# Rewriting everything behind the last context batch as one block, with some loads in smaller parts

### What is the reference?

```python
def ffn0(hs, Wq, bq, gamma, beta, key0, key1, down, up):       # H = 8, QD = 64
    q = (hs @ Wq + bq).reshape(B, S, H, QD)
    q = (q - q.mean((0, 1, 2))) / sqrt(q.var((0, 1, 2)) + 1e-5) * gamma + beta
    q0, q1 = l2norm(q[..., :32]), l2norm(q[..., 32:])
    s0, s1 = q0 @ l2norm(key0).T, q1 @ l2norm(key1).T
    # the 4 largest of each, all 16 sums, softmax -> w; idx = 32 * i0 + i1
    eh = gelu(einsum('bshkd,bsd->bshk', down[idx], hs))
    return einsum('bshko,bshk->bso', up[idx], eh * w)

x = x + tanh(g_xattn[0]) * xattn0(layernorm(x), ctx)   # 16 heads of 16, then W1, relu, W2
x = x + tanh(g_ffn[0]) * ffn0(layernorm(x), ...)       # batch norm over all 16 batches
x = x + tanh(g_xattn[1]) * xattn1(layernorm(x), ctx)   # 8 heads of 64
x = x + tanh(g_ffn[1]) * sum_e(layernorm(x) @ w1[e] @ w2[e])
```

### What does the change do?

`STEPS` ends at B - 1, and the three blocks become one: each engine's program runs on from the last step. The tail of batch 15, the statistics, the fourteen tiles of own keys and values (`OWN`, seven for each own row), the key scores and what follows are put in a new order. The Gram matrix now covers batches 0 to 14; batch 15 enters the statistics through its own projection, with the negated column sum as a 101st column (`xTe`). Row 1's down product moves into step B - 1 and its query projection to just before its key scores. The product of Gram matrix and Wqf is made transposed, in four tiles, with a transposed copy of the weights that is loaded as `wqfT`; this adds one load of 512 KB in two parts, and the sums over weighted squares go from TensorE to VectorE. Batches 13, 14 and 15 of the expert products are late ones; before, 14 and 15 were.

The loads of Wqf (two parts), of x[4:8] (two parts), of W2, of the down weights and of the weights of the second layer have new places. Early in the kernel 14 `keep_warm` matmuls are added. The up, query and output weights are loaded once the transposed scores of batch 15 are done. Temporary tiles share the space of tiles that are no longer used.

```diff
-        TAIL = ["nat", "oT", "hT", "y", "gram"]
-
-        OWN_AT = {B - 3: 0, B - 2: 1}
-        OWN_TAIL = TAIL[:4] + ["x2T", "down", "qf", "gram"]
+        TAIL = [["nat", "oT", "hT", "y", "gram"] for t in range(B)]
+        TAIL[B - 3] = ["nat", "oT", "hT", "y", "x2T", "down", "qf", "gram"]
+        TAIL[B - 2] = ["nat", "oT", "hT", "y"]
+        TAIL[B - 1] = ["nat", "oT", "x2T", "qf"]
 
...
-        HOSTS = [b for b in range(B + 1) if b not in (0, 6, 11)]
+        HOSTS = [b for b in range(B) if b not in (0, 6, 11)]
         LATE = range(len(HOSTS), B)
...
+        OWN = [(i, kind, n) for i in range(NB) for kind, count in (("K", 4), ("V", 3)) for n in range(count)]
+        OWN_BANK = [3, 4, 0, 3, 4, 0, 1, 2, 0, 1, 2, 0, 1, 2]
...
-                sp.dma_start(w2s[:], W2.rearrange("(k p) n -> p k n", p=128)).then_inc(mlp_loaded, 16)
-                sp.dma_start(xs[:, 4:8, :], x[4:8].rearrange("b s d -> s b d")).then_inc(rest_loaded, 16)
                 sp.dma_start(bqfs[:], bqf).then_inc(mlp_loaded, 16)
                 load_key_stacks(1)
+                sp.dma_start(w2s[:], W2.rearrange("(k p) n -> p k n", p=128)).then_inc(second_loaded, 16)
                 load_query_stacks(1)
+                sp.dma_start(xs[:, 4:6, :], x[4:6].rearrange("b s d -> s b d")).then_inc(x_pairs[0], 16)
                 sp.wait_ge(wparts_ready, 5)
...
+                    if b == 1:
+                        sp.dma_start(xs[:, 6:8, :], x[6:8].rearrange("b s d -> s b d")).then_inc(x_pairs[1], 16)
...
-                    if b == 9:
-                        sp.dma_start(wqf[:], Wqf.rearrange("(k p) n -> p k n", p=128)).then_inc(own_loaded, 16)
+                    if b in (12, 13):
+                        if b == 12:
+                            sp.wait_ge(wparts_ready, 13)
+                        k = 2 * (b - 12)
+                        sp.dma_start(wqfTs[:, k:k + 2, :], wqfT[128 * k:128 * k + 256, :].rearrange("(k p) n -> p k n", p=128)).then_inc(wqfT_loaded, 16)
+                    if b in (9, 10):
+                        k = b - 9
+                        sp.dma_start(wqf[:, k, :], Wqf[128 * k:128 * k + 128, :]).then_inc(own_loaded, 16)
+                    if b == 12:
                         sp.dma_start(downs[:], downT.rearrange("(k p) n -> p k n", p=128)).then_inc(own_loaded, 16)
...
+                for h in range(2):
+                    sp.wait_ge(st_full[h], stb(2, B - 1) + 1)
+                for w, source in ((ups, up), (wq1, Wq1), (wo1, Wo1)):
+                    sp.dma_start(w[:], source.rearrange("(k p) n -> p k n", p=128)).then_inc(weights_loaded, 16)
+                sp.wait_ge(late_loaded, 8 * 16)
+                sp.wait_ge(late_full, 1)
                 load_experts(LATE[-1])
...
+                act.wait_ge(o_full, B)
+                nc.scalar.activation(oTp[:], bank(6, 4, S), ACT.Copy).then_inc(o_free, 1)
+                act.wait_ge(tail_full, tail("oT", B - 1) + 1)
+                for k in range(2):
+                    last = nc.scalar.activation(oT[:, k, :], bank(7, 2, S)[:, k, :], ACT.Identity, bias=bvs[:, k:k + 1])
+                last.then_inc(tail_free, 1)
+                drain_own(0)
+                for k in range(4):
+                    act.wait_ge(h_part, k // 2 + 1)
+                    nc.scalar.activation(hT[:, k, :], bank(7 - 4 * (k // 2), 2, S)[:, k % 2, :], ACT.Relu, bias=b1s[:, k:k + 1]).then_inc(h_relu, 1)
+                act.wait_ge(down_free, 2)
+                nc.scalar.activation(hidden[:], hidden[:], ACT.Gelu).then_inc(gelu_done, 1)
...
+                act.wait_ge(tail_full, tail("x2T", B - 1) + 1)
+                nc.scalar.activation(xTe[:, :, 0:S], bank(7, 2, S), ACT.Copy, scale=0.5).then_inc(tail_free, 1)
+                act.wait_ge(tail_free, tail("qf", B - 1) + 1)
+                nc.scalar.activation(qsq15, bank(7, 4, S + 1)[:, :, 0:S], ACT.Square).then_inc(squared, 1)
+                drain_own(1, 2, 3)
+                for i in range(2):
+                    act.wait_ge(stack_loaded[i], STACKS * (B // 2))
+                act.wait_ge(qaffine, 1)
+                nc.scalar.activation(qn[:, 0], qall[:, :, 0:S], ACT.Identity, scale=qscale, bias=qshift).then_inc(qn_ready[0], 1)
+                drain_own(4, 5)
...
+                split_hi(act, B + 1, ctx_loaded, ctx_hi)
+                act.wait_ge(own_q_full, 1)
+                for c in range(4):
+                    last = nc.scalar.activation(qn[:, 1, c, :], bank(3, 4, S)[:, c, :], ACT.Identity, scale=qscale, bias=qbias[:, c:c + 1])
+                last.then_inc(qn_ready[1], 1)
+                act.wait_ge(qn_ready[1], 1)
+                nc.scalar.activation(qsq[:, 1], qn[:, 1], ACT.Square).then_inc(qsq_ready, 1)
+                weigh_exponentials(0)
+                drain_scores(1)
+                drain_own(7, 8, 9, 10, 11, 12, 13)
+                weigh_exponentials(1)
...
+                dve.wait_ge(gram_full, 1)
+                nc.vector.tensor_tensor(gram[:], bank(0, 2, D), gram[:], ALU.add).then_inc(gram_added, 1)
+                divide(B - 1)
...
+                dve.wait_ge(y15_full, 1)
+                dve.wait_ge(biased, B)
+                nc.vector.scalar_tensor_tensor(xs[:, B - 1, :], bank(6, D, parts=S), tgate[0:S, 0:1], xs[:, B - 1, :],
+                                               ALU.mult, ALU.add).then_inc(y15_added, 1)
+                dve.wait_ge(y15_added, 1)
+                norm(B - 1, 1, ln2_stat, ln2_var)
+                dve.wait_ge(wqfT_loaded, 2 * 16)
...
+                def weighted_squares(i):
+
+                    dve.wait_ge(z_full, 2 * i + 2)
+                    then(nc.vector.tensor_tensor(wz[:, 2 * i:2 * i + 2, :], bank(1 + i, 2, D), wqfTs[:, 2 * i:2 * i + 2, :], ALU.mult))
+                    nc.vector.reduce_sum(wzs[:, 2 * i:2 * i + 2], wz[:, 2 * i:2 * i + 2, :], AX.X).then_inc(wz_ready, 1)
+
+                need(dve, xsum_done, B)
+                norm_apply(B - 1, 1, ln2_rstd, xl2_ready)
+                weighted_squares(0)
+                weighted_squares(1)
+                dve.wait_ge(tail_full, tail("qf", B - 1) + 1)
+                nc.vector.reduce_sum(chan, bank(7, 4, S + 1), AX.X).then_inc(tail_free, 1)
...
+                dve.wait_ge(summed, 2)
+                then(nc.vector.reduce_sum(varq, psum[:, 5, 16:20], AX.X))
+                nc.vector.tensor_scalar(varq, varq, EPS, None, ALU.add).then_inc(varq_ready, 1)
+                dve.wait_ge(rstdq_ready, 1)
+                then(nc.vector.tensor_tensor(qscale, rstdq, gam[:], ALU.mult))
+                then(nc.vector.tensor_tensor(mean, mean, qscale, ALU.mult))
+                nc.vector.tensor_tensor(qshift, bet[:], mean, ALU.subtract).then_inc(qaffine, 1)
+                dve.wait_ge(qaffine, 1)
+                nc.vector.tensor_scalar(qbias, bqfs[:], qscale, qshift, ALU.mult, ALU.add).then_inc(qaffine, 1)
...
+                squares(0)
+                square_norms(0)
+                largest(0)
+                mark(0)
+                split_mix(dve, B + 1, ctx_hi, ctx_mix)
+                keep(0)
+                square_norms(1)
+                softmax(0)
+                cross(0)
+                halve(0, 4, 2, 1)
+                weigh(0)
+                largest(1)
+                after_ffn(0)
+                mark(1)
+                keep(1)
+                norm_apply(0, 0, ln3_rstd, xl3_ready)
+                softmax(1)
+                cross(1)
+                halve(1, 4)
+                mask_heads(0)
+                dve.wait_ge(late_full, len(LATE))
+                for mo in range(2):
+                    nc.vector.tensor_tensor(prod[:, mo, :], bank(3 + mo, D), prod[:, mo, :], ALU.add).then_inc(late_added, 1)
+                halve(1, 2, 1)
+                row_maxima(0, 0)
...
+                def own_products(*uses):
+
+                    for n in uses:
+                        i, kind, c = OWN[n]
+                        if n == 0:
+                            pe.wait_ge(wparts_ready, 13)
+                        if kind == "K" and c == 0:
+                            pe.wait_ge(ctx_lo, B + i + 1)
+                            pe.wait_ge(ctx_mix, B + i + 1)
...
+                        for j, (w, part) in enumerate(PASSES):
+                            if kind == "K":
+                                last = nc.tensor.matmul(bank(OWN_BANK[n], MP), wctx[:, w, KEY1.start + 128 * c:KEY1.start + 128 * c + 128],
+                                                        cparts[:, part, :], start=j == 0, stop=j == len(PASSES) - 1)
+                            else:
+                                last = nc.tensor.matmul(bank(OWN_BANK[n], HID, parts=MWIDE), cparts[:, part, chunk[c]], wctx[:, w, VAL1],
+                                                        start=j == 0, stop=j == len(PASSES) - 1)
+                        last.then_inc(own_full, 1)
...
+                keep_warm(3)
                 transpose_x(2)
+                keep_warm(3)
                 queries(2)
```

(167 more changed lines are left out.)

810 lines of the change are left out of this document (327 added, 483 removed).

### Where does the old version spend its time?

How to read it: one execution, slowest core, us unless ns; L and a number is a source line. 1 busy time by engine, 2 the same in 40 slices (tenths; PEclk the granted TensorE clock), 3 DMA queues, 4 the chain that set the end, 5 groups by cost and what they waited for, 6 DMA issues and landing times. The chain is left out here.

```text
span 470.7 us, 10810 instructions; the slowest of 8 cores (465.9 to 470.7 us)
## 1 busy us (share of the span) xinstructions
PE 436.0 (93%) x4237; PEld 375.8 (80%) x4237; DVE 317.7 (67%) x667; ACT 211.9 (45%) x463; POOL 123.6 (26%) x206
## 2 busy tenths in 40 slices
PE   7879799999999999999999999998988989998896
PEld 7768688889888788888988789886867868786685
DVE  4698187877878778787877888768411336996332
ACT  5424245636365473654636466362542132305440
POOL 5334033423223234231432243320110103411000
PEclk9987899999999999999999999999998997989999
DMA  7258796574856756567595644656320050000000
GB/s 180 84 121 217 156 226 173 126 207 118 203 178 151 186 132 162 163 159 186 130 254 161 171 104 101 192 155 171 114 91 0 1 201 2 0 2 0 1 1 17
DMA packets 47808, 58.83 MB, mean 125 GB/s; under 512 B 8894, under 2 KB 42382, under 8 KB 47758
## 3 DMA queue, kind: packets, MB, share of 16 engines
q1 hardware_dynamic: 46926, 57.51, 46.5%
q10 hardware_dynamic: 832, 0.63, 0.6%
HBM read 30.28 MB, written 0.20 MB: 65 GB/s over the span
## 5 line engine op out<-in xcount | busy, mean ns | idle before, releaser
L701 DVE TENSOR_REDUCE mx<-psum 100x4 f32<-100x1444 f32 (+1 forms) x72 | 106.6, 1489 | 18.3 <-PE psum L908 18.2
L547 ACT ACTIVATE prob<-psum 120x800 f32<-120x800 f32 (+1 forms) x96 | 75.4, 845 | 25.6 <-PE psum L929 25.6
L929 PE MATMUL psum<-qstack,kstack 128*122 128x200 f32 x384 | 56.6, 283 | 2.5 <-ACT prob L547 1.6
L974 PE MATMUL psum<-e 128*128 128x256 f32 x224 | 55.9, 394 | 0.0
L929 PEld LDWEIGHTS psum<-qstack,kstack 128*122 128x122 f32 x384 | 48.5, 186 | 6.7 <-ACT prob L547 5.4
L860 PE MATMUL psum<-wctx,cparts 128*122 128x256 f32 (+1 forms) x255 | 46.1, 313 | 1.3 <-POOL cparts L237 1.2
L974 PEld LDWEIGHTS psum<-e 128*128 128x128 f32 x224 | 41.6, 195 | 7.0 <-issue 2.1
L860 PE MATMUL psum<-cparts,wctx 128*128 128x362 f32 x180 | 40.7, 361 | 1.8 <-DVE klo L675 1.8
L947 PE MATMUL psum<-prob,v 120*32 120x100 f32 (+1 forms) x1536 | 36.8, 250 | 2.7 <-issue 2.7
L860 PEld LDWEIGHTS psum<-wctx,cparts 128*122 128x122 f32 x255 | 36.6, 193 | 2.9 <-POOL cparts L237 1.4
L947 PEld LDWEIGHTS psum<-prob,v 120*32 120x32 f32 (+1 forms) x1536 | 33.0, 109 | 5.3 <-issue 3.4
(11 more groups left out here) (230 smaller groups left out, 758.4 us busy)
## 6 DMA issues: line engine op xcount, KB each, us to landing
kstack<-khi SPq DMA_DIRECT2D x128, 90.5 KB, 3.3
e<-in_w1T SPq DMA_DIRECT2D x16, 512.0 KB, 4.2
e<-in_w SPq DMA_DIRECT2D x16, 512.0 KB, 5.9
qstack<-qhi SPq DMA_DIRECT2D x128, 50.0 KB, 2.0
kstack<-klo SPq DMA_DIRECT2D x64, 90.5 KB, 3.3
ctx<-in_ctxT SPq DMA_DIRECT2D x15, 361.0 KB, 4.1
qstack<-qlo SPq DMA_DIRECT2D x64, 50.0 KB, 2.0
xs<-in_x SPq DMA_DIRECT2D x4, 200.0 KB
```

What stands on the lines that cost most here:

```text
L547: nc.scalar.activation(prob[0:MSIZE[mc], mc, 8 * h:8 * h + 8, :].rearrange("p (g j) s -> p g (j s)", g=2), psum[0:MSIZE[mc], 2 * h:2 * h + ...
L701: nc.vector.reduce_max(mx[:, 8 * c + 2 * q + a:8 * c + 2 * (q + heads):2], psum[0:S, q:q + heads, 0:M], AX.X).then_inc(quad_free, 1)
L929: last = nc.tensor.matmul(bank(2 * h + q // 2, 4 * S, parts=MWIDE)[:, 2 * S * (q % 2):2 * S * (q % 2) + 2 * S], kstack[:, b % 2, h, q, chu ...
L974: last = nc.tensor.matmul(bank(bk, D), e1[:, e % 2, k, 128 * mo:128 * mo + 128], e2[:, e % 2, k, :], start=k == 0, stop=k == 3)
```

### What were the times without the change?

| quantity | value |
|---|---|
| median of 3 runs (lowest to highest) | 469.52 us (469.13 to 472.72) |
| profiled execution | 472.39 us |
| span of its slowest core, core 5 | 470.7 us |
| spans of the 8 cores | 465.9 to 470.7 us |
| mean granted clock of TensorE by core | 0.971 to 0.985 of full |
| TensorE busy with matmuls | 436.0 us, 93% |
| TensorE busy with weight loads | 375.8 us |
| VectorE, ScalarE, GpSimd busy | 317.7, 211.9, 123.6 us |
| moved by DMA | 58.83 MB, mean 125 GB/s |

### What happened to the run time?

Change in run time: -3.0%.

The new kernel takes 454.2 us (median of 4 runs, 453.38 to 458.59) against 469.86 us for the kernel before in the same comparison: ratio 0.9695, 95% interval 0.966 to 0.9731, 14.3 us less by the ratio (the plain medians differ by 15.7 us). The profiled execution took 453.5 us; its slowest core, core 4, has a span of 451.8 us.

What follows compares the result with a forecast made beforehand. Behind the last context batch the prediction saw a serial chain, partly padded by TensorE, as the limit, not TensorE's arithmetic. Heads 7.5 us sooner and 2 us early gave 469.5 - 7.5 - 2 = 460 us, range 452 to 466.

Steps and rivals of the forecast that it cites:

- First term: Behind the last context batch: own row 0's key scores start near 380 us instead of 396, 16 us sooner.
- Second term: Key scores to heads: gate product only 10 us sooner, then VectorE's second marking, 2.7 us; heads start about 7.5 us sooner.
- Third term: At 50 to 55 us: W2 and x in smaller, later parts and some fills save 2 us.
- too much padding: Fills between last step and first head delay real work; removing them gains 5 us or more; no chance given.
- the block edges: Edges behind the last step and before key scores held engines back; two meetings cost 4 us or more; no chance given.
- The forecast's way to the other side: VectorE's gate-product wait before second marking gives back 7.5 us, early fills delay work 3 us: 472 us; no separate chance.

### Why was the prediction right in its direction and too small in its size?

The forecast was 460 us in a range of 452 to 466; the new kernel takes 454.2. That it gets faster, and that the place to look is the chain ahead of the first key scores, held. The step from chain to microseconds did not hold in three terms. A chain is here a row of instructions of several engines, each of which waits for the one before.

**The main cause.** Behind the last batch the kernel before has a serial chain that makes the key scores of own row 0 wait: row 1's projections, batch 15's tail with the second layer's tiles in it, and statistics that take batch 15 through the summed Gram matrix. The change shortens it from 44.5 to 21.6 us (last values to first key scores, medians over the cores), and puts the second layer's key and value tiles (five matmuls each) and expert products behind it, where VectorE is busy with its long selection of the top 4. Of the 22.9 us, 7.7 are given back up to the second attention's first head maximum, because that later stretch is now the one with the work in it, and on four of the cores at a lower clock; 15.1 us remain, and the ratio of the timed runs, 0.9695, makes 14.3. With the Gram products alone put back behind batch 15's projection the kernel took 462.8 us, a ratio of 0.9822 and 6.0 us over the new kernel, and the chain was 5.3 us longer; with five tiles alone put back into batch 15's tail 460.87 us, 3.6 us over by the ratio, and the chain was 4.3 us longer; with two points where the engines wait for each other put back 457.8 us, 0.4 us over. With all three back it took 474.16 us. On the two cores whose granted clock did not fall to 0.81 there, that is 10 to 14 us over the new kernel from the last values to the end, so these three together are most of the gain.

**The clock in these figures.** TensorE's granted clock has a part in what was gained and in what was given back, and no run isolated it. In the kernel before, six cores have a mean clock of 0.88 in the chain and take 44.4 to 44.5 us, two have 0.92 and take 42.8 and 42.9; in the new kernel all have 1.00. So 0.04 of clock goes with about 1.6 us of chain, and the 0.12 between 0.88 and 1.00 may hold about 4.8 of the 22.9 us, an estimate by that step. The lower clock came with TensorE's waits: on core 3 it was busy 3.53 of 5 us from 350 to 355 us, and its clock was 0.69 from 355 to 360. So the shorter chain and its clock can hardly be told apart. Behind the key scores it is the other way round. On the four cores of the new kernel that keep 1.00 up to the head maximum, the way from the first key scores takes 34.1 to 34.2 us, 4.8 more than the 29.3 before; on the slowest core, at 0.87, it takes 39.0 us, 9.7 more.

**What the traces show but no run isolated.** The three parts together made the chain 8.9 us longer, out of 22.9. The rest lies in what else left it: in the kernel before row 1's transposes, down product and projection stood between the last values and batch 15's transposes (7.2 us on core 3, now 0.9), the key norms followed the statistics, and an expert product (3.6 us on core 3) and two column-sum products (1.8 and 1.9 us) stood in it. How these divide was not tried.

**First term, key scores 16 us sooner.** The forecast priced six tiles ahead of them at 13 us, 2.2 us for a key tile and 2.0 for a value tile, as five matmuls times their mean of 435 and 395 ns. Those matmuls overlap. Their group's busy time divided by the tiles gives 1.4 us (5.6 us for four, at a clock partly at half) and 1.2 us (3.7 for three), and after the change 1.2 and 1.25 on the slowest core. So the six cost about 7 us, not 13. The forecast expected 26 us from 353 us on, which on the core it read is 1.3 us behind the last values (351.7), so 27.3 us; measured are 21.6. This is the term of the sum that was mis-sized: the key scores come 22.9 us sooner behind the last values, not 16. The forecast put the Gram matrix with batch 15's own work. Its products with the query weights no longer wait for batch 15: on core 3 of the new kernel they run from 347.2 to 355.0 us, before that batch's rows are normalised at 356.3, and with the products put behind batch 15's projection the chain was 5.3 us longer.

**Second term, what is given back.** The forecast had 5 to 6 us up to the gate product (24 or so against 18.8) and 2.7 us for VectorE's second marking behind it. Measured are 2.9 us (21.75 against 18.85) and 4.8 us (15.25 against 10.45). The sum of 7.7 us is near the 8.5 foreseen, the parts are not, and that the sum came near is luck: it runs from 4.8 us to 9.7 us over the cores, the more the lower their clock. The order was read rightly: VectorE does wait for the gate product now (on core 3 it is busy 2.51 of 5 us from 384 to 389 us).

**Third term, 2 us early.** This failed whole. The kernel before shows 2.15 of 5 us busy there on the core that was read. With the early loads and the 14 warming matmuls undone, the new kernel took 455.79 us, at a ratio to the kernel before of 0.9686 where the new kernel has 0.9695; with them alone in the kernel before, the ratio was 0.9997 (0.9979 to 1.0015). The forecast took 2.85 us of idle TensorE at 50 to 55 us for a lasting cost. It belonged to the one profiled execution, which took 472.39 us where the median was 469.86: the kernel before without its later fills, whose start is the same, did not have it. By the median stretches the three errors add up: 6.9 us more from the first term, 0.8 from the second and 2 less from the third turn the forecast's 9.5 us (7.5 and 2) into 15.2, and 15.1 were measured.

**The rivals.** That the kernel before suffered from too much padding falls: with its fills left out it took 471.6 us, a ratio of 1.0029. That the block edges held it back falls with the 0.4 us that two added waits of all engines for each other cost, though in the trace they make the chain 1.9 us longer. The forecast's way to the other side, in which VectorE's wait gives back everything, did not come: 7.7 of 22.9 us went that way.

### What carries over to other kernels?

Price a group of overlapped matmuls by its busy time over its number of tiles, not by count times mean. Before a stop is counted as a cost, compare the profiled execution's own time with the median of the timed runs: if it is slower by as much as the stop, the stop may be its alone. Where a reduction over all batches holds up a long selection on another engine, take the last batch out of the big product and put independent tiles behind the point at which the selection can start, not ahead of it. Compare the cores of one execution: where the same stretch differs with the granted clock, part of a gain or loss is the clock's.

### What did the runs show of the hardware that was not expected?

The kernel before, as profiled, has TensorE standing for up to 2.7 us at its first values, at about 52 us, waiting for nothing that the profile shows:

```profile
PE psum L947 <- issue: 2.7, 1, 2.7
```

It stands 1.3 to 2.7 us on seven cores of that execution, 0.2 us on core 1, and not at all on any core of the other eight kernels' profiled executions. What sets it off stays open; an instruction load on queue q8 falls beside it.

In the profiled executions a granted clock of 0.81 came up in one kernel of nine, the new kernel with the Gram products, the five tiles and the two waits of all engines put back (474.16 us), on cores 2 to 7 from about 371 us to the end, between and behind stretches at 0.5 (1.2 GHz); cores 0 and 1 were back at 1.00 (2.4 GHz). All four timed runs of that kernel lie between 473.13 and 475.17 us, though the cores that were slowed differ: in the one of 473.13 us only cores 4 and 5 have a mean clock below 0.97. The Trainium skill, in "TensorE: Matmul & The Clock Gate", Part 1, describes a peak-current limiter that takes a whole die to 13/16 of the clock once three of its cores run dense matmuls. The level agrees, 13/16 being 0.8125. In these traces its reach and its condition do not: of cores 0 to 3, which are one die, only 2 and 3 were slowed, and none of the other eight profiled executions shows 0.81 on any core, though all eight cores run dense in them (TensorE 97.2 to 97.5 of 100 us busy from 100 to 200 us at 1.00 in the kernel before). One timed run without a trace is nearer to it: in the execution of 508.48 us, of the new kernel with the two waits of all engines alone, the four cores of one die have mean clocks of 0.815 to 0.830 and the other four 0.992 to 1.0.
